# The weighted pass of a graph-attention layer: the sum of each group goes through ScalarE and GpSimd in place of DVE

### What is the reference?

```python
e = jax.nn.leaky_relu(a_src[src] + a_dst[dst], NEG_SLOPE)
m = jax.ops.segment_max(e, dst, num_segments=N)
e = jnp.exp(e - m[dst])
s = jax.ops.segment_sum(e, dst, num_segments=N)
alpha = e / (s[dst] + 1e-16)
msg = h[src] * alpha[:, :, None]
out = jax.ops.segment_sum(msg, dst, num_segments=N).reshape(N, H * C)
```

### What does the change do?

For this pass alone, ScalarE copies the group's sum from its PSUM bank into one of two 128x132 buffers in SBUF (`drain`), and GpSimd reads the block number singly and adds the buffer to the block (`add`). PE's next matmul into the bank waits for the copy. DVE has no addition and no block numbers left; before it overwrites a one-hot it waits for the matmul that read it. PE reads its block number singly, in the look-up of each group, in place of the batch.

```diff
+    pool_adds = kind in ("gat",)
+    cleared, drained = k.sem(n + "cleared"), k.sem(n + "drained")
+    shares = k.wk[:, 256:256 + 2 * width].rearrange("p (s c) -> p s c", s=2) if pool_adds else None
...
+            def add(g, i, j):
+
+                b = block_number(pool, g, j)
+                pool.wait_ge(drained, g + 1)
+                wait(pool, added, g)
+                mine = k.acc[:, bass.ds(b * width, width)]
+                pool.tensor_tensor(mine, mine, shares[:, j % 2, :], ALU.add).then_inc(added, 1)
+
+            if pool_adds:
+                pool.wait_ge(cleared, 1)
+                turns(pool, [({"gat": 6, "value": 3}[kind], add)])
+                return
...
+            def drain(g, i, j):
+
+                act.wait_ge(matched, g + 1)
+                wait(act, added, g - 1)
+                act.activation(shares[:, j % 2, :], agg[j % sum_ring][:, 0:width], ACT.Copy).then_inc(drained, 1)
...
-                        "gat": [(3, exp_scores), (0, turn_hot)],
+                        "gat": [(3, exp_scores), (0, turn_hot), (6, drain)],
...
-                    wait(pe, added, g + 1 - sum_ring)
+                    wait(pe, drained if pool_adds else added, g + 1 - sum_ring)
...
-                  reads={"gat": 2, "logit": 2}.get(kind))
+                  reads={"logit": 2}.get(kind))
...
             def make_hot(g, i, j):
 
+                if pool_adds:
+                    wait(dve, matched, g + 1 - GB)
...
+                if pool_adds:
+                    dve.sem_inc(cleared, 1)
...
-                "gat": [(3, sum_scores), (4, message), (3, lean_scores), (0, make_hot), (3, lower_scores), (6, add),
+                "gat": [(3, sum_scores), (4, message), (3, lean_scores), (0, make_hot), (3, lower_scores),
                         (3, bound_scores)],
...
-                reads={"max": 2, "gat": 6, "value": 3}.get(kind))
+                reads={"max": 2, "value": 3}.get(kind))
```

### Where does the old version spend its time?

The page is one execution under the profiler, slowest core; times in us unless marked ns, Lnnn a source line. Parts: engine busy times, 40 slices in busy tenths (PEclk is TensorE's granted clock), DMA queues, the critical chain, the costliest instruction groups (busy, mean ns, idle before and its releaser), DMA issues. The chain is left out here.

```text
span 18623.0 us, 247512 instructions
## 1 busy us (share of the span) xinstructions
PE 10454.4 (56%) x45199; PEld 7350.4 (39%) x45200; DVE 8384.5 (45%) x36079; ACT 3812.3 (20%) x12262; POOL 6906.7 (37%) x7336
## 2 busy tenths in 40 slices
PE   5555555510001666397757777788854444446667
PEld 4444444400001666244422222477753333335534
DVE  6333333300002888801256666666654444457721
ACT  0111111100000222000056776522221111111100
POOL 1444444477775000000056666300005555545400
PEclk8555555555555555598878888877766666668878
DMA  0000000000001666475544434422214444444345
GB/s 21 1 1 1 1 1 1 1 25 2 19 18 50 194 193 193 146 279 205 193 99 90 90 89 89 74 63 64 63 51 122 122 121 121 121 103 119 108 155 190
DMA packets 1812382, 1676.68 MB, mean 90 GB/s; under 512 B 271444, under 2 KB 1664048, under 8 KB 1773712
## 3 DMA queue, kind: packets, MB, share of 16 engines
q1 hardware_dynamic: 1291008, 1199.97, 21.0%
q0 software_dynamic: 234960, 339.86, 8.5%
q10 hardware_dynamic: 286272, 135.29, 2.5%
HBM read 1160.30 MB, written 514.00 MB: 90 GB/s over the span
## 5 line engine op out<-in xcount | busy, mean ns | idle before, releaser
L1395 POOL DMA_INDIRECT room<-tab_h,idx x1664 | 1588.6, 955 | 4385.9 <-POOLq L2115 3458.6
L1395 POOL DMA_INDIRECT acc<-tab_kv,idx x1664 | 1588.6, 955 | 3156.7 <-POOLq L2115 2047.8
L1474 PE MATMUL banks<-acc,room 128*128 128x512 f32 x3328 | 1803.0, 686 | 782.6 <-DVE acc L1511 459.3
L852 POOL DMA_INDIRECT by_src<-big,h x1568 | 1523.6, 972 | 1858.3 <-DVE h L580 1408.6
L1424 ACT ACTIVATE acc<-ident,room 128x128 f32<-128x128 f32 x5824 | 1762.8, 388 | 841.3 <-DMA x<-in_x 262.5
L1495 DVE TENSOR_SCALAR room<-ramp,loc 128x128 f32<-128x128 f32 x6656 | 1804.6, 316 | 264.6 <-issue 262.5
L852 POOL DMA_INDIRECT by_dst<-x,h x1568 | 1667.4, 1063 | 534.2 <-issue 499.1
L1146 DVE SCALAR_TENSOR_TENSOR acc<-acc,h,banks 128x128 f32<-128x128 f32 x3966 | 1080.1, 341 | 1516.5 <-remote 1214.6
L1476 PE MATMUL banks<-room 128*128 128x132 f32 (+1 forms) x6656 | 1323.0, 348 | 582.2 <-DVE acc L1505 299.2
L1442 PE MATMUL banks<-ident,room 128*128 128x128 f32 x3328 | 917.1, 369 | 1051.1 <-DVE room L1495 948.9
L1474 PEld LDWEIGHTS banks<-acc,room 128*128 128x128 f32 x3328 | 657.8, 215 | 1926.5 <-issue 1287.3
(11 more groups left out here) (411 smaller groups left out, 15866.2 us busy)
## 6 DMA issues: line engine op xcount, KB each, us to landing
big<-cells SPq DMA_DIRECT2D x262, 1568.0 KB
cells<-acc SPq DMA_DIRECT2D x1985, 64.0 KB, 1.5
cells<-acc ACTq DMA_DIRECT2D x1984, 64.0 KB
head_rows<-room SPq DMA_DIRECT2D x416, 264.0 KB
room<-head_rows SPq DMA_DIRECT2D x416, 264.0 KB, 2.9
acc<-w_rows SPq DMA_DIRECT2D x208, 512.0 KB
value_rows<-acc SPq DMA_DIRECT2D x416, 256.0 KB
room<-value_rows SPq DMA_DIRECT2D x416, 256.0 KB, 2.9
```

The source lines that it names most:

```text
L852: pool.indirect_dma_start(self.target, bass.IndirectOffsetOnAxis(self.slots[:, t:t + 1], axis=0), self.rec[:, t, :], None).then_inc(self.s ...
L1395: pool.indirect_dma_start(far[:, m % BODY, 0:row], None, table, bass.IndirectOffsetOnAxis(k.idx[:, m:m + 1], axis=0)).then_inc(k.gathered[ ...
L1474: last = pe.matmul(k.psum[G * (j % MAX_RING) + t][:, :], oh, rhs, start=True, stop=True)
```

### What were the times without the change?

| | before |
|---|---|
| median of 3 runs | 18594.5 us |
| the profiled execution: time, span | 18624.75 us, 18623.0 us |
| weighted pass, first to last start of the addition | 11957.5 to 13727.8 us |
| 12500 to 13500 us: PE, DVE, ACT, POOL busy | 861.94, 640.59, 265.66, 0.00 us |
| granted clock of PE in that stretch | 0.79 |
| the addition (L1505) in it: 470 times, mean | 283 ns |
| the copy of the turned one-hots out of their bank (L1404, ACT), mean | 383 ns |

### What was expected?

PE and DVE were taken to limit the weighted pass in turns. Per group 1.53 - 0.1 + 0.2 = 1.63 us, times 8 plus 0.5: 13.5 us a body against 16.95, over 104 bodies 360 us; prediction 18,240 us, range 18,060 to 18,500.

### Faster or slower?

New time over old: 1.0618, so slower.

The changed kernel takes 19746.92 us, the median of 8 runs, against 18598.94 us of the kernel before on the same chip, also 8 runs: a ratio of 1.0618, interval 1.0606 to 1.0629. It is slower by 1,148 us. In the two profiled executions the span grew by 1119.2 us and the weighted pass by 1123.6 us, so all of the loss lies in that pass.

What follows compares the result with a forecast made beforehand.

Steps and rivals of the forecast that it cites:

- a copy on ScalarE, which has room: Weighted pass: the change adds a copy on ScalarE, taken to have room; the sum gives it no time of its own.
- The way to slower: Weighted pass: a hole in PE every group, clock low throughout, 2.5 us a group, 18,960 us; slower had chance 0.08.
- The half about the ring: Within the slower case: the ring of two through ScalarE and GpSimd, as alternative to PE's reads, leaves PE's hole.
- the upper clock: PE in the weighted pass: the clock likely holds its upper level, since the stop before its fall is gone.
- the stop once a body: At each body's start PE and DVE stand 2.3 to 2.4 us, reading eight block numbers in one batch; the change removes it.
- The sum itself: Weighted pass: 1.63 us a group, times 8, plus 0.5 us loop turn: 13.5 us a body against 16.95, winning 360 us.
- the addition taken from DVE: DVE loses a 0.28 us addition per group, counted as 0.1 us because it fills a dependent pair's latency.
- the slow groups behind it: PE's first groups after each stop, about 2.5 us apart at the lower clock; if three stay slow, 60 us won.
- Contention of DVE and GpSimd: Weighted pass: beside GpSimd's work two one-hots cost DVE 1.03 us against 0.48 without; priced at 0.2 us a group.
- the 0.33 us estimated: GpSimd's addition for 128x132, estimated at about 0.33 us from 0.59 us for 128x256.

### Why was the prediction wrong?

It said 18,240 us, faster by 360; the measured time is 19746.92 us, slower by 1,148.

**The main cause.** The changed order makes PE, ScalarE and PE again run one after the other in every group. PE may sum the next group only when ScalarE has copied out the sum that lies in the same bank, that of two groups before. In ScalarE's order this copy stands behind the copy of the turned one-hots, which needs PE's transposes, the last work of PE's step. So PE stands still from the end of its transposes for ScalarE's two copies, 0.55 us from the start of the first to the end of the second, and the hand-overs: 0.69 us in each group. This hole holds the granted clock at 0.50 throughout, and a group takes 3.48 us instead of 2.13. With the copy of the sum put ahead of the other two on ScalarE, and nothing else altered, the kernel took 18245.3 us against 18677.5 us of the kernel before on that chip: from 6.2% slower to 2.3% faster. Four PSUM banks instead of two, with the copy left where it was, gave 18244.7 us.

**The step that failed: "a copy on ScalarE, which has room".** ScalarE had room, and has it still (436 us busy of 2000). Room is not the question: the copy was not late for lack of time but because of what it was queued behind. The prediction checked the length of the copy and of the addition, and not which earlier wait each of them inherits from its queue. Before, PE waited on DVE's addition for that bank, and DVE's queue had nothing in front of the addition that hung on PE's transposes of the same step.

**The way to slower was named, with too little weight and too low a price.** It said that the reads of PE or the ring through ScalarE and GpSimd would leave a hole in every group and the clock low throughout, 2.5 us a group, and gave all slower cases 0.08. The half about the ring came true. The price was short because 2.5 us is PE's work at the lower level without the hole, with each sum begun 0.2 us ahead of the end of the transposes; in the serial ring the work of 2.82 us and the hole of 0.69 us add up to 3.5 us. Of the culprits named, PE's reads are innocent: with the batch put back the kernel took 1.0630 of the time before, against 1.0618 without it. GpSimd is too: its addition is done 2.6 us before the next sum is copied.

**The clock: the right mechanism, used on one side only.** The prediction expected the upper clock because the stop once a body, 2.3 us in 17, would go. It went, and a hole of 0.69 us in each 3.5 us came, which holds the clock lower than the longer, rarer stop had (0.50 against 0.78). Two more unused matmuls per step filled the hole: the clock rose to 1.00 and the kernel fell to 18808.0 us (ratio 1.0069), although PE does more. So of the loss of 3.48 - 1.60 = 1.88 us a group against the kernel with the copy put first, 1.23 us are the clock and 0.65 us the ring at the upper clock. The Trainium skill, "TensorE: Matmul & The Clock Gate", section "A second HAM failure mode: psum-queue depth-cycling", tells of a kernel whose PE idles briefly between groups while cycling through PSUM banks, so that its clock swings between both levels. This case agrees that short repeated holes cost the clock, but here no swing shows: it was 0.50 or 0.51 in each tenth of the 2.9 ms of the pass.

**The sum itself was sound once the ring is out.** It gave 13.5 us a body and 360 us; with the copy put first a body takes 8 x 1.60 = 12.8 us and 432 us are won. The stop of 2.4 us shrinks to 0.4 us and the clock stays at 1.00. A fast group takes 1.51 us, as before (1.53): the addition taken from DVE bought next to nothing. The gain is thus that of the stop and of the slow groups behind it. The body came out 0.7 us shorter than forecast, mostly since contention was priced too high.

**Contention of DVE and GpSimd: there, but at about half the price.** The prediction put 0.2 us a group on it and expected DVE's one-hots to stretch. GpSimd's addition takes 0.46 us where it has the field to itself, not the 0.33 us estimated. With the copy put first it takes 0.57 us in most groups, beside one-hots that keep their 0.47 us. In one group of four one of the two one-hots is held (202 of 1624 in the pass, up to 0.55 us in place of 0.28). The small operation right behind stretches as well, a 128x8 tensor-scalar from 0.17 to 0.24 us in the fast groups. On average the one-hots grow from 0.28 to 0.31 us each and this operation from 0.16 to 0.23 us, together 0.12 us a group. Against this the missing addition saved 0.08 us: in a fast group the operations on either side of it start 0.19 us apart (12500.61 and 12500.80) in place of 0.27 before (13011.75 and 13012.02). With two idle matmuls added, the tensor-scalar took 0.42 us, from 12502.48 to 12502.90, and the addition beside it ran from 12502.41 to 12502.87. The Trainium skill, "SBUF — State Buffer", section "SBUF: two separate sides", says that a GpSimd operation and a DVE operation in a two-port mode or with two SBUF inputs take a shared pair of ports as an exclusive lock, and that the one that comes second fully blocks. The two ends 0.03 us apart agree; whether this DVE operation is of that kind, no run here shows.

### What carries over to other kernels?

Before work moves to an engine with time to spare, follow the queue it joins: as ScalarE's copy did here, an operation at the end of an engine's step waits for everything that the operations ahead of it wait for, and whoever waits for it inherits this. If the receiver of that result is the engine that feeds the operations ahead, the move closes a ring; put the operation ahead of them, or give the buffer between one more slot.

Price a small hole in PE that recurs in every group by what the granted clock does, and not by its length; some more unused matmuls show in one run whether the clock is the matter.

### What was not expected of the hardware?

- A hole of 0.69 us in each step of 3.5 us holds the clock at 0.50 without a break, with PE busy for 1612.28 of 2000 us; a stop of 2.3 us in each body of 17 us had left it at 0.78, and with all but 0.26 us of the hole filled, in steps of 2.25 us, it was 1.00.
- A batch of eight register reads, 1.93 us long, stopped PE for 2.3 us in the kernel before, where it began with no matmul queued. It costs nothing that can be told where it begins with 1.8 us of matmuls still queued (ratios 1.0630 with it and 1.0618 without, intervals overlapping).
- The profile puts most of PE's new wait down to DVE's one-hots (428 of 571 times); in the step shown these end 0.1 us before the copy, which the runs show to be what PE waits for. A wait for several semaphores is best read with the code beside it, and tested by moving the suspect.
